# Multi-graph network with a routed expert layer: the router of a pair of graphs over two steps, four payload buffers, biases of the first layers added to the weights, and a new order of the step on every engine

### What does this kernel compute?

```python
# layer 0
x = x + relu(norm_adj(adj) @ (layernorm(x) @ W0.T + b0))          # degree-normalised adjacency
y = layernorm(x)
shared = relu(relu(y @ sW1 + sb1) @ sW2 + sb2) @ sW3 + sb3         # 256 -> 256 -> 128 -> 256
gates  = softmax(y @ gW + gb); topv, topi = top_k(gates, 2); topw = softmax(topv)
experts: relu(relu(y @ eW1[e] + eb1[e]) @ eW2[e] + eb2[e]) @ eW3[e] + eb3[e]   # 4 experts
x = x + shared + sum of the two chosen experts, weighted by topw
# layer 1
x = x + mask * relu(norm(adj + I) @ (layernorm(x) @ W1.T + b1))
z = layernorm(x); probs = softmax(z @ router_w.T); top 2 of 8, weights made to sum to 1
x = x + sum over the two experts of weight * (gelu(z @ w1[e] + b1[e]) @ w2[e] + b2[e])
```

### Which lines change?

- TensorE no longer adds the biases of the two graph-convolution linears, of the shared first layer (S1), of the four expert first layers (E1) and of the gate by a matmul (the gate's by VectorE) in every pair. The high and low parts of the transposed input are made of the input plus 1.0, and before the loop, or in its first step, TensorE sums the columns of each weight (fp32), and VectorE adds (bias - column sum)/256 to every weight of the column. The bias of S2 and of the output stays a matmul.
- The router of pair k-3 is split: its normalisation and transposes stay in step k, its product RL, the choices and POS go to the next step. There are 32 + 4 steps. `pay` and `idx` have four buffers in place of two.
- The residual of each convolution goes from GpSimd to VectorE: ScalarE scales and rectifies in place in the PSUM bank, and VectorE adds the bank to x.
- The weights are loaded in an order by first use, and are split in four parts by first use; the first step begins with the first part.
- The order of the work within a step is new on every engine.

The diff, cut to its core ("..." marks what is left out, removed lines of the step functions among it):

```diff
-pay = [keep(f"pay_{s}", [P, T, ROW]) for s in range(2)]
-idx = [keep(f"idx_{s}", [P, 2, T], i32) for s in range(2)]
+pay = [keep(f"pay_{s}", [P, T, ROW]) for s in range(RING)]
+idx = [keep(f"idx_{s}", [P, 2, T], i32) for s in range(RING)]
...
-STEPS = PAIRS + RING - 1
-FIRST = RING
+STEPS = PAIRS + RING
+FIRST = RING + 1
...
 # ScalarE
-    def conv_out(job, n, dst, gph, d):
+    def conv_out(name, n, gph, d):
+        job = f"{name}g{gph}"
         full(job, n)
         for i in range(2):
+            half = ps[BANK[job]][:, i * D:(i + 1) * D]
             t = 2 * gph + i
-            ins = nc.scalar.activation(dst[:, t, :], ps[BANK[job]][:, i * D:(i + 1) * D], ACT.Relu, scale=d[:, t:t + 1])
-        ins.then_inc(bank_free[BANK[job]], 1)
+            ins = nc.scalar.activation(half, half, ACT.Relu, scale=d[:, t:t + 1])
+        ins.then_inc(conv_scaled[name], 1)
...
+                high_lifted(f"xT1k{i}", b, xThB[:, i, :])
         if A:
             high_scaled("T0g1", a, ThA, 1, dsc[slot(a)][:, 0, :])
+        if C_:
+            norm(c, "2", x[slot(c)], xnY)
         if D_:
...
+            if d[1] != 0 or d[2] >= RING:
+                act.wait_ge(scattered[slot(d)], scatter_value(d))
+            norm(d, "3", x[slot(d)], pay[slot(d)])
+        if B or E_:
+            act.wait_ge(shift_ready, val(b, 1, 1))
+            nc.scalar.activation(ch["ex"][:, :, :], ch["key"][:, :, :], ACT.Exp).then_inc(exp_ready, 1)
+        if B:
+            for m in range(2):
+                high(f"S1m{m}", b, hh[:, m, :], ACT.Relu)
         if starts(k):
             degrees(nxt)
+        if B or E_:
+            act.wait_ge(diff_ready, val(b, 1, 1))
+            nc.scalar.activation(ch["pr"][:, 0:T, :], ch["w"][:, 0:T, :], ACT.Exp).then_inc(exp2_ready, 1)
         if C_:
...
+            for i in range(KD):
+                high_lifted(f"xT2k{i}", c, xThY[:, i, :])
         if A:
             for q in range(2):
...
+                conv_out("M0", a, q, dsc[slot(a)][:, 0, :])
+        if k[1] == 0 and k[2] == 0:
+            for i in range(1, 4):
+                split_high(i)
         if B:
             for i in range(2):
                 high(f"E1e{i}", b, hh[:, 2 + i, :], ACT.Relu)
+        if B:
             high("S2", b, s2h[:, :], ACT.Relu)
...
         if C_:
             for q in range(2):
                 high_scaled(f"T1g{q}", c, ThY, q, dsc[slot(c)][:, 1, :])
+        if D_:
+            router_in(d, 0)
         if B:
             high("E1e2", b, hh[:, 0, :], ACT.Relu)
             expert_out(0, b)
+        if D_:
+            router_in(d, 1)
+        if B:
             high("E1e3", b, hh[:, 1, :], ACT.Relu)
...
             full("CBT", b)
...
         if C_:
...
-            if k[1] == 0 and k[2] == STEPS - 2:
...
+            conv_out("M1", c, 0, dsc[slot(c)][:, 2, :])
+        if starts(k):
+            norm(nxt, "0", x[slot(nxt)], xnA)
         if B:
             expert_out(1, b)
             for i in range(2):
...
+        if C_:
+            conv_out("M1", c, 1, dsc[slot(c)][:, 2, :])
+        if k[1] == 0 and k[2] == STEPS - 3:
+            weights_high(0)
+            weights_high(1)
+        if last:
+            nc.scalar.activation(warm[:, :], minus_half[:, 0:1], ACT.Gelu)
         if starts(k):
             lead_rows(nxt)
         if A:
+            if k[1] == 0 and k[2] == 0:
+                act.wait_ge(w_ready, 7)
+                act.wait_ge(mb_kept, 2 * 16)
             norm(a, "1", x[slot(a)], xnB)
         if starts(k):
             lead_adj(nxt)
...
 # VectorE
+    def residual(n, name, q):
+        job = f"{name}g{q}"
+        dve.wait_ge(conv_scaled[name], val(n, 2, q + 1))
+        half = x[slot(n)][:, 2 * q:2 * q + 2, :].rearrange("p a b -> p (a b)")
+        V.tensor_tensor(half, half, ps[BANK[job]][:, :], ALU.add).then_inc(bank_free[BANK[job]], 1)
...
+    def fold(i):
+        dve.wait_ge(fold_sum, i + 1)
+        for ins in [V.scalar_tensor_tensor(out=w, in0=sums, scalar=1.0 / (LIFT * D), in1=w, op0=ALU.mult, op1=ALU.add)
+                    for w, sums in fold_views(i)]:
+            pass
+        ins.then_inc(folded, 1)
...
+        chain = choices(b, e, B, E_) if B or E_ else iter(())
         go = lambda: next(chain, None)
         if k[1] == 0 and k[2] == 0:
             lead_rows(a)
             lead_adj(a)
+        if C_:
+            stats(c, "2", x[slot(c)])
+        if B:
+            for i in range(KD):
+                low_lifted(f"xT1k{i}", b, xTlB[:, i, :], xThB[:, i, :].bitcast(fp32))
+        if D_:
+            summed(d, "M1")
+            stats(d, "3", x[slot(d)])
         if A:
             low_scaled("T0g0", a, TlA, ThA, 0, dsc[slot(a)][:, 0, :])
...
+        go()
+        go()
         if A:
             low_scaled("T0g1", a, TlA, ThA, 1, dsc[slot(a)][:, 0, :])
...
         go()
         go()
         go()
+        if D_:
+            row_scales(d)
+        go()
+        go()
+        if B:
+            low("S1m0", b, hl[:, 0, :], hh[:, 0, :].bitcast(fp32), ALU.max)
+        go()
+        if B:
+            low("S1m1", b, hl[:, 1, :], hh[:, 1, :].bitcast(fp32), ALU.max)
         for i in range(KD):
             if C_:
...
+                low_lifted(f"xT2k{i}", c, xTlY[:, i, :], xThY[:, i, :].bitcast(fp32))
+        for mark in chain:
+            if mark == "gates":
+                break
+        if A:
+            for q in range(2):
+                residual(a, "M0", q)
+        if B:
+            low("E1e0", b, hl[:, 2, :], hh[:, 2, :].bitcast(fp32), ALU.max)
+        for _ in chain:
+            pass
+        if B:
+            low("E1e1", b, hl[:, 3, :], hh[:, 3, :].bitcast(fp32), ALU.max)
+        if B:
+            low("S2", b, s2l[:, :], s2h[:, :].bitcast(fp32), ALU.max)
+        for q in range(2):
+            if C_:
+                low_scaled(f"T1g{q}", c, TlY, ThY, q, dsc[slot(c)][:, 1, :])
         if starts(k):
             dve.wait_ge(x_loaded[slot(nxt)], x_value(nxt))
             stats(nxt, "0", x[slot(nxt)])
             degree_factors(nxt)
...
+        if k[1] == 0 and k[2] == 0:
+            for i in range(1, 3):
+                fold(i)
+            other_biases()
+            for i in range(1, 4):
+                split_low(i)
+            gate_weights()
+        if B:
+            for i in range(2):
                 low(f"E1e{2 + i}", b, hl[:, i, :], hh[:, i, :].bitcast(fp32), ALU.max)
...
         if A:
...
+            summed(a, "M0")
             stats(a, "1", x[slot(a)])
...
+        if C_:
+            residual(c, "M1", 0)
         if B:
             for i in range(2):
                 job = f"G{i}"
...
                 job = f"G{i}"
...
+        if C_:
+            residual(c, "M1", 1)
+        if k[1] == 0 and k[2] == STEPS - 2:
+            dve.wait_ge(rstd_ready["3"], PAIRS)
+            V.memset(b2r[:, :].bitcast(fp32), 0.0).then_inc(b2_clear, 1)
+            weights_low(0)
+            weights_low(1)
         if starts(k):
             lead_rows(nxt)
...
+        if B:
+            gated_sum(b, 0)
         if starts(k):
+            scales(nxt)
             lead_adj(nxt)
         if B:
...
-                V.tensor_tensor(half, half, ps[BANK[job]][:, :], ALU.add).then_inc(bank_free[BANK[job]], 1)
+            gated_sum(b, 1)
...
 # GpSimd
-    def residual(n, name, add, ready):
...
-            job = f"{name}g{q}"
-            pool.wait_ge(bank_free[BANK[job]], val(n, USES[BANK[job]], USE[job] + 1))
-            half = lambda b: b[:, 2 * q:2 * q + 2, :].rearrange("p a b -> p (a b)")
-            G.tensor_tensor(half(x[slot(n)]), half(x[slot(n)]), half(add), ALU.add).then_inc(ready, 1)
...
+        if active(c):
             power(c, "2", T)
...
-            residual(a, "M0", xnA, x1_ready)
+        if active(d):
+            power(d, "3", T)
+        if active(sent):
+            send(sent)
         if starts(k):
             power(nxt, "0", 12)
...
+        if active(a):
             power(a, "1", T)
...
-            residual(c, "M1", xnY, x3_ready)
-            power(c, "3", T)
...
 # TensorE
-    def linear(n, name, xt, h, l, w, bias, graphs=range(2)):
+    def linear(n, name, xt, h, l, w, graphs=range(2)):
         if 0 in graphs:
             read_out(f"{xt}k1", n)
...
             for i in range(2):
                 t = 2 * q + i
                 o = ps[BANK[job]][:, i * D:(i + 1) * D]
-                mm(o, ones_r[:, 0:P], brow[:, B0[bias]:B0[bias] + D], start=True, stop=False)
                 for k in range(KD):
                     cols = slice(t * P, (t + 1) * P)
-                    ins = mm3(o, (h[:, k, cols], l[:, k, cols]), W(w, k * D, D), False, k == KD - 1)
+                    ins = mm3(o, (h[:, k, cols], l[:, k, cols]), W(w, k * D, D), k == 0, k == KD - 1)
...
-        dense(n, f"E1e{i}", e_blocks, [(xThB[:, k, :], xTlB[:, k, :]) for k in range(KD)], B0["eb1"] + i * EH1)
+        dense(n, f"E1e{i}", e_blocks, [(xThB[:, k, :], xTlB[:, k, :]) for k in range(KD)], None)
...
+    def column_sums(i):
```

(193 more changed lines are left out.)

235 lines of the change are left out of this document (60 added, 175 removed).

### What does the profiler show before the change?

The page is one execution under the profiler, slowest core; times in us unless marked ns, Lnnn a source line. Parts: engine busy times, 40 slices in busy tenths (PEclk is TensorE's granted clock), DMA queues, the critical chain, the costliest instruction groups (busy, mean ns, idle before and its releaser), DMA issues. The chain is left out here.

```text
span 2080.1 us, 46413 instructions
## 1 busy us (share of the span) xinstructions
PE 1940.8 (93%) x14153; PEld 1796.4 (86%) x14154; DVE 1375.2 (66%) x4575; ACT 1253.7 (60%) x2743; POOL 961.6 (46%) x926
## 2 busy tenths in 40 slices
PE   2899999999999999999999999998599999999997
PEld 2789888889899888888889988986399999999997
DVE  5567787777777787777877778756755555433332
ACT  3566666656676666666666666644256656555564
POOL 2124443443445444444434544343344444677777
PEclk9899999999999999999999999998599999999999
DMA  5101112111121111111111111003343434677775
GB/s 152 31 21 42 42 42 63 55 50 42 43 65 60 43 42 42 64 59 45 42 43 67 57 42 42 32 32 112 93 124 122 130 120 134 135 125 127 125 129 73
DMA packets 125382, 151.38 MB, mean 73 GB/s; under 512 B 17986, under 2 KB 112752, under 8 KB 125171
## 3 DMA queue, kind: packets, MB, share of 16 engines
q1 hardware_dynamic: 84902, 79.92, 13.9%
q0 software_dynamic: 38720, 67.82, 13.4%
q10 hardware_dynamic: 1552, 1.09, 0.2%
HBM read 76.70 MB, written 74.15 MB: 73 GB/s over the span
## 5 line engine op out<-in xcount | busy, mean ns | idle before, releaser
L1161 POOL TENSOR_TENSOR rs<-vp,minus_half 128x4 f32<-128x4 f32 (+1 forms) x128 | 174.8, 1365 | 680.2 <-DVE vp L728 575.0
L1186 POOL DMA_INDIRECT routed<-pay,idx x248 | 240.7, 970 | 87.9 <-issue 87.9
L1221 POOL DMA_INDIRECT out<-ysb,isel x136 | 211.0, 1552 | 69.2 <-issue 52.7
L1114 DVE TENSOR_TENSOR hTl<-bank,hTh 128x512 fp32r<-128x512 f32 x136 | 94.1, 692 | 199.1 <-ACT hTh L663 199.1
L1218 POOL DMA_INDIRECT out<-ysb,isel x136 | 133.9, 985 | 172.4 <-DVE ysb L1124 147.6
L663 ACT ACTIVATE hTh<-bank 128x512 fp32r<-128x512 f32 x136 | 81.3, 598 | 218.3 <-PE bank L1469 218.3
L706 DVE SCALAR_TENSOR_TENSOR hl<-bank,hh 128x512 fp32r<-128x512 f32 x192 | 128.1, 680 | 123.4 <-ACT hh L480 121.4
L719 DVE BATCH_NORM_STATS2 st<-x 128x6 f32<-128x256 f32 x512 | 177.4, 408 | 3.0 <-DMA x<-in_x 1.7
L1249 PE MATMUL bank<-w1h,gTh 128*128 x544 | 166.4, 306 | 1.2 <-DVE gTl L1108 0.7
L1108 DVE SCALAR_TENSOR_TENSOR gTl<-bank,gTh 128x512 fp32r<-128x512 f32 x136 | 94.0, 691 | 98.1 <-ACT gTh L653 97.1
L1251 PE MATMUL bank<-w1h,gTl 128*128 x544 | 154.9, 285 | 0.0
(11 more groups left out here) (262 smaller groups left out, 6988.9 us busy)
## 6 DMA issues: line engine op xcount, KB each, us to landing
g<-routed SPq DMA_DIRECT2D x272, 130.5 KB, 2.3
adj<-in_adj SPq DMA_DIRECT2D x31, 512.0 KB, 4.7
x<-in_x SPq DMA_DIRECT2D x31, 512.0 KB, 4.0
out<-ysb,isel POOLq DMA_INDIRECT x272, 3.6
routed<-cst SPq DMA_DIRECT2D x32, 130.5 KB, 3.4
routed<-pay,idx POOLq DMA_INDIRECT x256, 3.9
w1l<-in_w SPq DMA_DIRECT2D x16, 256.0 KB, 6.2
adj<-in_adj ACTq DMA_DIRECT2D x1, 512.0 KB, 5.3
```

The source lines that it names most:

```text
L1114: V.tensor_tensor(hTl[v][:, :], ps[4 + v][:, :], hTh[v][:, :].bitcast(fp32), ALU.subtract).then_inc(hT_lo, 1)
L1161: G.tensor_tensor(rs[q][:, 0:cols], vp[q][:, 0:cols], minus_half[:, 0:cols], ALU.pow).then_inc(pow_ready[q], 1)
L1186: G.indirect_dma_start(out=routed[i], out_offset=bass.IndirectOffsetOnAxis(ap=idx[s][:, i, t:t + 1], axis=0), in_=pay[s][:, t, :], in_offs ...
L1221: G.indirect_dma_start(out=out, out_offset=at, in_=ysb[q][:, i, :], in_offset=None, bounds_check=TOK - 1, oob_is_err=False, compute_op=ALU ...
```

### How long did it take before?

| | |
|---|---|
| measured time, median of 3 | 2082.61 us (2080.15 to 2085.09) |
| the profiled execution's own time | 2082.34 us |
| its span in the trace | 2080.1 us |
| PE (TensorE matmul) busy | 1940.8 us, 93% |
| DVE (VectorE) busy | 1375.2 us, 66% |
| ACT (ScalarE) busy | 1253.7 us, 60% |
| POOL (GpSimd) busy | 961.6 us, 46% |
| low part of a 128x512 block, VectorE, mean | 680 ns |
| residual addition of a 128x512 block, GpSimd, mean | 1300 ns, 64 listed in that group |

### Faster or slower?

Faster: a run takes 2.9% less time than it did.

The kernel after takes 2022.69 us (median of 4, 2018.29 to 2024.37) against 2081.38 us for the kernel before on the same chip: ratio 0.971, 95% interval 0.9696 to 0.9725, 58.7 us less. The profiled execution took 2023.23 us, its span is 2021.4 us.

What follows compares the result with a forecast made beforehand. The prediction took TensorE to bound stage A and summed 2082.6 - 74 - 20 + 14 - 6 + 8 = 2004.6 us. It forecast 2003 us, range 1975 to 2035.

Steps and rivals of the forecast that it cites:

- The main cause of the gain: Stage A, TensorE: six 512-column and eight 256-column bias matmuls a pair go, 2.3 us a pair, 74 us over 32 pairs.
- busy at full clock: Stage A, between 700 and 1300 us: TensorE is the bound, busy 582.5 of 600 us at full clock.
- The wait for the gated block: TensorE's wait for the gated block's low part before the output product mostly goes: 0.7 us a pair, about 20 us.
- New waits for VectorE: Stage A: VectorE takes four additions a pair from GpSimd, 88% busy; new short waits of 0.4 us a step, 14 us.
- The start: TensorE idles 20 to 30 us while weights load; starting with the first part of them saves some 6 us.
- The tail: End of stage A: another step, whose choices follow those of the pair before in series, costs 8 us more.
- The forecast's strongest way to a slower kernel: Stage A: VectorE's fixed order becomes the bound, each step 43.5 us, ending at about 2100 us; chance of slower 0.05.

### Why was the prediction right, and too high in its gain?

The forecast was 2003 us within 1975 to 2035 (its terms add up to 2004.6); the kernel took 2022.7 us, 58.7 us less than before instead of 79.6. The number lies in the range, but not every step of the reasoning held, and misses on both sides cancelled in part.

**The main cause of the gain holds.** The forecast priced the 14 removed bias matmuls of a pair at 2.3 us, 74 us in all. With matmuls of zeros of the same shapes put back into the new order, the kernel took 2097.2 us, 74.5 us more than the 2022.7 us without them; with the router product moved to the start of the step in both, the difference was 64.2 us (2089.4 against 2025.2). TensorE's work bounds stage A, and this removal is the main cause of the faster time.

**But it needed the new order, which the forecast counted only for one wait.** The same matmuls left out of the old order made the kernel slower: 2101.2 against 2081.4 us. TensorE's time without a matmul grew from 34.3 to 74.3 us in 1200, with waits for VectorE's low part of the S2 block (30.8 us, 3.8 before), for the gated block and for the gate weights, and its clock fell to 0.97. The new order and all other parts of the change, with the matmuls in, are slower too (2097.2 us). Of these kernels only the one with both is faster. The forecast treated the removal and the order as terms of a sum, and they are not.

**The step that failed: "busy at full clock".** The forecast took full clock in stage A over to the kernel after. Its granted clock between 700 and 1300 us is 0.95, where the kernel before had 1.00. In most steps it falls to 1.2 GHz for about 3.4 us, in some for twice as long, right after the router and gate products, 32 matmuls of 4 or 8 columns in a row (3.5 us), and the next 512-column matmuls start 0.42 us apart instead of 0.23. The new order had put the two products side by side. The clock was 0.96 from 100 to 1300 us and 0.95 from 700 on; taken as 0.955, it costs 0.045 of a step of 41.4 us, 1.9 us, or some 54 us in the 29 steps between the start of the third and that of the 32nd, which are called the loop here. This is more than the whole shortfall of 20 us; terms that came out better than forecast, below, gave part of it back.

That the clock is the reason, and not VectorE's share, took three runs. With the router product moved to the start of the step the clock was 0.99, and the time still 2025.2 us, since the gap it left opened waits for VectorE: TensorE's time without a matmul went from 15.2 to 42.7 us. With the transposes of the gated layer's input also moved ahead of the whole first convolution's linear, so that its two halves filled that gap, the kernel took 1984.0 us, and with the counting matmuls moved behind an expert product as well 1976.7 us, at clock 0.99 and with 14.9 us without a matmul. VectorE had the same instructions in all of them.

The Trainium skill ("TensorE: Matmul & The Clock Gate", section "HAM oscillation — how this bites in real kernels") puts such a fall of the clock down to waits in which TensorE idles. This case's trace differs: TensorE was busy for 4.00 of the 4.00 us before the fall, with small matmuls. The measurement decides: here the clock falls without an idle TensorE. Idle time ahead of a fall is seen too, in the fastest of these kernels (1976.7 us), where a fall at 688 us comes behind a stall of 1.96 us and the router product.

**The wait for the gated block** was expected to go, 20 us. It did: 19.5 us in 28 pairs before, 0.2 us in 29 pairs after, with half of the second convolution in between.

**New waits for VectorE** were sized at 14 us, too much. With the four additions of a pair taken over (0.68 us each, 116 in 29 pairs), it is busy 498.4 of 600 us (83%, forecast 88%), and TensorE waited for it under 3 us in 1200.

**The start** was sized at 6 us; the third step begins 9.1 us earlier. The first product of the first convolution starts at 22.4 instead of 37.0 us, and part of that is given back in the first step, which lasts 34.0 instead of 22.5 us.

**The tail** was expected to cost 8 us. From the start of the 32nd step to the end it takes 3.1 us less. The extra step is there, with 12.2 us of waits for the choice mask, but a wait of 13.4 us for the last pair's normalised payload is gone, which the forecast had not set against it.

The forecast's strongest way to a slower kernel, VectorE ahead of TensorE in a fixed order, did not come about in the new order; it is what the old order without the bias matmuls showed. Left open: why the clock falls in the old order when only the bias matmuls go, why it is 0.97 and not 0.99 with the router product moved and the bias matmuls present, and some 14 us of the loop's gain (29 steps of 2.3 us and the 20 us wait, less 54 us, are 33 of the 46.5 us). A small part of these 14 us is only moved: the router's second half begins one step later, so the loop has one router product less (1.7 us) and the tail one more.

### What carries over to other kernels?

A matmul that only adds a bias is worth its distance to the next one, but only where the engines that feed TensorE have time to spare at that point: with 14 of them a pair left out, the old order became 20 us slower, and a fitting order 64 to 75 us faster. After a reordering, read the granted clock of the stage before counting busy time, and keep groups of tiny matmuls apart, with wide ones between them. Where a group is moved, ask what its old place was hiding, and put other ready work there.

### What did the runs show of the hardware that was not expected?

- TensorE's granted clock fell from 2.4 to 1.2 GHz for about 3.4 us in a stretch where it never idled, after 32 matmuls of 4 or 8 columns; such an fp32 matmul holds it 0.11 us, as long as one of 256 columns in the rounded fp32 format (0.12 us), so a page of the profile that shows TensorE 98.7% busy (1184.8 of 1200 us) can hide the loss.
- With a fall of the clock in nearly every step the steps still came out at the same length again and again, 40.9 us in the kernel after, so an even rhythm is no sign of a full clock; with the same matmuls in another order and few falls, most steps took 39.3 us.
- Fewer instructions on the engine that bounds the kernel made it slower (2101.2 against 2081.4 us), at a busy share that fell from 97.1 to 93.8% in the loop.
